# Moving two loads of x behind a pair of A's blocks, and GpSimd's powers among its centrings, in a two-layer graph kernel

## The diff under test

x's first two groups are loaded one pair later, after the third and the seventh pair. VectorE's statistics start at other rounds, and its scales at rounds 16, 31, 41 and 54 in place of 16, 28, 38 and 46. On GpSimd the powers of group 0 move from behind the four centrings to places between them; the order in the other groups stays.

```diff
                 block_in(q, g, h)
                 if g != h:
                     block_in(q, h, g)
-                if h == min(g + 1, NQ - 1):
+                if h == (2 if g == 0 else NQ - 1):
                     sp.dma_start(H0[:, QT * g:QT * g + QT, :], x_t[:, QT * g:QT * g + QT, :]).then_inc(x_in0[g], 16)
@@
-            STATS_AT = (8, 20, 30, 34)
+            STATS_AT = (11, 25, 33, 37)
+            SCALES_AT = (16, 31, 41, 54)
             DEGREES_AT = tuple(max(rows_added(g) - 1, QT * own(g) + QT - 1 + LAG_M) for g in range(NQ))
@@
                     if n == DEGREES_AT[g]:
                         degrees(g)
-                    if n == DEGREES_AT[g] + 1:
+                    if n == SCALES_AT[g]:
                         scales(g)
@@
-            for g in range(NQ - 1):
+            centred(0)
+            centred(1)
+            rstd_first(0)
+            centred(2)
+            degree_pow(0)
+            centred(3)
+            for g in range(1, NQ - 1):
                 for t in range(QT * g, QT * g + QT):
                     centred(t)
                 rstd_first(g)
                 degree_pow(g)
```

## The computation

```python
# x: 2048 x 512, adj: 2048 x 2048, all float32
h = maximum(layernorm(x), 0)
A = (adj + adj.T) * 0.5 + I
dinv = where(A.sum(1) > 0, A.sum(1) ** -0.5, 0)
x = x + adj @ (dinv[:, None] * A * dinv[None, :]) @ h
h = maximum(layernorm(x), 0)
q, k, v = (h @ W.T + b for W, b in the three pairs)
z = (q @ k.T) / sqrt(512) * adj
x = x + relu(softmax(where(z == 0, -10000, z), axis=1) @ v)
```

## Baseline

| What | Value |
| --- | --- |
| median of three runs | 867.41 us (866.78 to 868.29) |
| the profiled execution: its time, its span | 867.16 us, 865.4 us |
| busy share of TensorE, VectorE, ScalarE, GpSimd | 97%, 63%, 30%, 11% |
| chain that ended last: TensorE, DMA, VectorE, GpSimd | 86%, 4%, 3%, 1% |
| head, 0 to 20 us: TensorE busy; DMA rate of 10 to 20 us | 7.33 us; 387 GB/s |
| 70 to 80 us: TensorE busy | 9.44 us |
| 80 to 160 us: TensorE busy | 80.00 us |

### One profiled run, no edit

How to read it: one execution, slowest core, us unless ns; L and a number is a source line. 1 busy time by engine, 2 the same in 40 slices (tenths; PEclk the granted TensorE clock), 3 DMA queues, 4 the chain that set the end, 5 groups by cost and what they waited for, 6 DMA issues and landing times.

```text
span 865.4 us, 11383 instructions
## 1 busy us (share of the span) xinstructions
PE 841.1 (97%) x3834; PEld 707.4 (82%) x3834; DVE 543.7 (63%) x1025; ACT 256.6 (30%) x508; POOL 91.4 (11%) x63
## 2 busy tenths in 40 slices
PE   4899999999999999999999999999999999999998
PEld 3787888888888888888899977888888888888886
DVE  2885533345477888888555466666663666666674
ACT  1554422234232222222212122312233122312242
POOL 0675000000002222222200000000000000000000
PEclk9999999999999999999999999999999999999999
DMA  9960004000278989885210455515555455515571
GB/s 344 386 243 0 1 1 145 0 0 0 42 130 170 170 170 170 171 170 121 74 49 0 92 103 122 121 67 118 122 122 109 74 121 121 118 53 123 123 117 49
DMA packets 175044, 95.90 MB, mean 111 GB/s; under 512 B 136864, under 2 KB 144800, under 8 KB 172960
## 3 DMA queue, kind: packets, MB, share of 16 engines
q1 hardware_dynamic: 166368, 91.51, 46.4%
q10 hardware_dynamic: 8640, 3.94, 1.7%
HBM read 66.33 MB, written 8.39 MB: 86 GB/s over the span
## 4 chain that ended last, share of the span: by engine, by line
PE 86%; DMA 4%; DVE 3%; SPq 3%; POOL 1%; issue 1%; ACT 1%; ACTq 0%; DVEq 0%
PE bank L258 28%; PE bank L260 28%; PE bank L259 28%; SPq L269 3%; DMA P_blk<-prob 2%; DMA S<-in_adj 2%; DVE P_T L879 1%; POOL H L1331 1%; ACT prob L785 0%; DVE S L917 0%; DVE bn L900 0%; SPq L277 0%; PE bank L414 0%; DVE prob L1171 0%; PE bank L396 0%
## 5 line engine op out<-in xcount | busy, mean ns | idle before, releaser
L258 PE MATMUL bank<-V,ring_hi 128*128 128x512 f32 x256 | 100.0, 391 | 4.0 <-DVE ring_lo L884 4.0
L258 PE MATMUL bank<-G_hi,ring_hi 128*128 128x512 f32 x256 | 101.9, 398 | 0.4 <-DVE G_lo L944 0.4
L260 PE MATMUL bank<-G_hi,ring_lo 128*128 128x512 f32 x256 | 99.8, 390 | 0.0
L258 PE MATMUL bank<-U,ring_hi 128*128 128x512 f32 x256 | 99.7, 389 | 0.0
L259 PE MATMUL bank<-G_lo,ring_hi 128*128 128x512 f32 x256 | 99.7, 389 | 0.0
L259 PE MATMUL bank<-V,ring_hi 128*128 128x512 f32 x256 | 99.6, 389 | 0.0
L260 PE MATMUL bank<-HT,q_T 128*128 128x512 f32 x256 | 99.6, 389 | 0.0
L260 PE MATMUL bank<-V,ring_lo 128*128 128x512 f32 x256 | 99.6, 389 | 0.0
L258 PE MATMUL bank<-HT,q_T 128*128 128x512 f32 x256 | 99.6, 389 | 0.0
L259 PE MATMUL bank<-HT,q_T 128*128 128x512 f32 x256 | 99.6, 389 | 0.0
L260 PE MATMUL bank<-U,ring_lo 128*128 128x512 f32 x256 | 99.6, 389 | 0.0
(11 more groups left out here) (131 smaller groups left out, 1453.3 us busy)
## 6 DMA issues: line engine op xcount, KB each, us to landing
S<-in_adj SPq DMA_DIRECT2D x16, 1024.0 KB, 14.5
A_blk<-in_adj SPq DMA_DIRECT2D x64, 256.0 KB, 5.2
prob<-in_adj SPq DMA_DIRECT2D x16, 1024.0 KB, 4.8
P_blk<-prob SPq DMA_DIRECT2D x60, 256.0 KB, 6.9
H<-in_x SPq DMA_DIRECT2D x4, 1024.0 KB, 14.1
x_in<-in_x SPq DMA_DIRECT2D x16, 256.0 KB, 2.6
x_scratch<-x_out SPq DMA_DIRECT2D x16, 256.0 KB, 2.1
x_in<-x_scratch SPq DMA_DIRECT2D x16, 256.0 KB, 2.7
```

What stands on the lines that cost most here:

```text
L258: nc.tensor.matmul(pe_out, hi_l, hi_r, start=first, stop=False)
L260: return nc.tensor.matmul(pe_out, lo_l, hi_r, start=False, stop=last)
```

## Timing with the edit

Change in run time: +0.4%.

The changed kernel takes 870.69 us (median of nine runs, 869.92 to 873.01), the kernel before 867.38 us beside it. The ratio is 1.004 with a 95% interval of 1.0032 to 1.0049: slower by 2.8 to 4.3 us.

What follows compares the result with a forecast made beforehand. TensorE is busy without a gap after the first 80 of 867 us, so only when it leaves the head counts. Terms +1.0 - 0.5 = +0.5 us gave 867.9 us, expected within 866.1 to 869.6 us.

Steps and rivals of the forecast that it cites:

- the chain of group 0: In the head: third pair lands near 16.8 us, variance about 30.4, scales about 34.5 (were 32.41), TensorE about 2 us later.
- the first term: Seventh pair (n = 24): TensorE, about 2 us later at group 0, reaches it near 43.5 us, not 42.46; +1.0 us.
- its case for the slower side: Later statistics also hold up n = 25 to 31, TensorE restarts at lower clock after idle before 24.95 us: 869.8 us.
- The term for group 0: Group 0's late scales, up to n = 24: +1.0 us in the sum, the landing no longer waited for.
- the second term: After n = 24: group 1's statistics fill VectorE at n = 25 to 28; 0.4 to 0.6 us return at last scales.
- the gain at the seventh pair: At 42.46 us (n = 24): landing comes 2.7 us earlier, so TensorE's 0.86 us of idling for it is gained.

## Afterwards

### Why the prediction was wrong

The change was forecast at 867.9 us, no difference, between 866.1 and 869.6; it took 870.69 us.

**The main cause.** With x's first group loaded behind the third pair of A, its statistics were moved on VectorE from rounds 8 to 11 to rounds 11 to 14. Only one of the four then fits before the fourth pair lands; the others stand among that pair's adds, the variances come at 30.01 us, and GpSimd's power, centring and power end at 34.3 us. VectorE and ScalarE wait for them in order, and TensorE for ScalarE's mirror copy. With everything else of the change kept, and only these statistics started at round 8 again, the kernel took 866.85 us, ratio 0.9991 (0.9981 to 1.0001), where the change has 1.004 (1.0032 to 1.0049). So with the statistics left at their rounds the new order of the loads costs nothing. With the part for group 0 alone the kernel took 871.41 us; with the part for groups 1 to 3 alone 868.11 us, and with only GpSimd's new order for group 0 867.44 us, the kernel before beside them 867.86 us.

**Right: the chain of group 0.** The forecast had the third pair near 16.8 us (16.75), the variances at 30.4 us (30.01), the scales at 34.5 us (34.34), TensorE about 2 us late (2.42, the wait for ScalarE ending at 36.53 and not 34.11). The landing follows from the queue: with one block of 1 MB less ahead of it, which is 2.7 us at 387 GB/s, the third pair comes that much earlier. The Trainium skill, "DMA: Bandwidth & Descriptors", section "Queues, rings and completion order", says that each DMA engine takes the descriptors of a ring in order; the trace agrees, as the pair that was put ahead of x's group in the queue was there for TensorE at 16.75 us and not at 19.53.

**Wrong, the first term: "reaches n = 24 near 43.5 us".** This is when TensorE was to start round 24, the first of the seventh pair, about 2 us of lateness included; it came there at 45.51. The step took TensorE's work behind the wait at its usual speed. After waits of 1.85 and 2.08 us, with 2.3 us of work between, the granted clock was 0.50 from 38 to 40 us, and the same instructions took 4.46 us where they had taken 2.83: 1.6 us. The forecast knew of a slower clock, but placed it at the restart at 24.95 us, and only in its case for the slower side; in the changed kernel the clock there was 1.00. The term for group 0 was +1.0 and measured +3.0 at round 25. With group 0's part alone the clock did fall before the fourth pair, in 4.53 us of idling, and TensorE came to the wait for ScalarE 1 us later; behind that wait, after 1.66 and 2.07 us of standing, it kept the full clock. So the clock cost about 1 us in one trace and 1.6 us in the other, at different places, and both times on top of the wait. No run kept TensorE's clock up throughout with the wait in place, so how much of the median is the clock's is open, and so is why it fell at 37 us in one trace and not in the other.

**Wrong, the second term: "0.4 to 0.6 us return at the last scales".** The return itself came: the stall at the last scales is gone, which gave 0.7 us at rounds 52 and 53, and 1.2 us in all came back between rounds 44 and 57. But the term counted nothing against it, and two new stalls of TensorE for VectorE ate it. Group 1's statistics start at round 25 and end at 55.6 us; GpSimd needs until 60.57 us for its centrings and powers, and VectorE, which meets the scales in round 31, stands 1.66 and 0.82 us for them. VectorE then has eight statistics in rounds 33 to 40 and works 14.31 of the 15 us from 62 to 77 us, while TensorE's rounds get shorter (1.1 us for round 40, 0.8 us for round 41). That cost 0.8 us in round 35 and 1.8 us in round 44. In all, 1.5 us were lost behind round 25 in the trace, where 0.4 to 0.6 us were to return, and as much in the two other traces with the new later places. The forecast named the crowding only for rounds 25 to 28, and to 31 in its case for the slower side, where TensorE lost nothing (+3.00 us at round 25, +2.98 at round 34).

**Right in its size, not in its source: the gain at the seventh pair.** The forecast put the 0.86 us of idling down as gained, as the pair lands 2.7 us earlier. TensorE no longer waits, and that gave 1.1 us (+4.08 at round 24 to +3.00 at round 25). But TensorE came there so late that the pair would have been there without its new place: with group 0's part alone, where it kept the old one, the wait was gone too and gave the same 1.1 us (+3.39 to +2.31). So in the changed kernel, where TensorE was later still, the seventh pair's earlier landing bought nothing. It did where TensorE was in time: with the part for groups 1 to 3 alone round 25 came 1.2 us early.

The sum in the trace: +2.4 (scales of group 0), +1.6 (clock), -1.1 (seventh pair), +0.8 and +1.8 (VectorE in rounds 35 and 44), -1.2 (later rounds), +4.3 us, and 0.2 of small drifts: +4.5 us at round 57; the span grew by 4.2 us and the median by 3.3. The span and the head differ since later waits vary from one execution to the next: one for VectorE's ring_lo in the last phase took 2.02 us in the trace before and 0.41 in the one after, and a clock fall followed the wait ahead of it in the latter.

### What to carry to other kernels

When a load moves in a shared queue, follow what hangs on its data, not only the load it makes room for: here 2.7 us of earlier landing were worth 1.1 us at the seventh pair, and only where TensorE came in time to need them, while at the third pair the move went with small statistics put behind the next big landing, at the head of a chain over four engines that each work in order. If a load comes a little late for its place in an engine's program, waiting for it there (0.77 us) can be much cheaper than moving its work behind the next burst (3.8 us between the two medians, 870.69 and 866.85, of different sets of runs). Ask of every gain whether the engine will still be waiting there once the losses ahead of it are counted. A new TensorE wait that closely follows another can cost more than its own length, as the work behind it may run at half clock: it did in one of the two traces here that had such a pair of waits.

### What the runs showed of the hardware

The length of the idle stretch alone did not tell whether the clock fell. After 2.79 and 2.86 us idle before the fourth pair it stayed at 1.00 in two traces (the kernel with the early statistics and the changed kernel). After 2.41 us before the third pair it fell to 0.65 (mean of 16 to 19 us) in the changed kernel, while with group 0's part alone it stayed at 1.00 through 2.06 us at the same place. Behind two waits for ScalarE in a row it fell after 1.85 and 2.08 us in the changed kernel and not after 1.66 and 2.07 us with group 0's part alone (1.00 from 36 to 40 us). Windows of the changed kernel:

```profile
16.00:19.00 3.00, 2.25 (x11) 2.25 (x12) 0.70 (x2) 0.54 (x2) 0.00 (x0) 0.65 1.05 386
22.00:25.00 3.00, 0.14 (x2) 0.12 (x2) 1.11 (x4) 0.69 (x2) 1.68 (x1) 1.00 1.05 386
25.00:27.00 2.00, 2.00 (x19) 2.00 (x20) 1.32 (x4) 0.80 (x3) 0.32 (x1) 1.00 1.06 387
```

The kernel with group 0's part alone shows the first of these places with the full clock:

```profile
16.00:19.00 3.00, 2.23 (x20) 2.23 (x21) 1.39 (x4) 0.91 (x3) 0.00 (x0) 1.00 1.05 385
```

With the clock kept there, TensorE finished the third pair sooner, idled 4.53 us instead of 2.86 before the fourth pair, and lost the clock there instead. No run shows what decides it.
